# Rounded and remainder weights in one buffer, units in other slots, weights split first

**Profile.** How to read it: one execution, slowest core, us unless ns; L and a number is a source line. 1 busy time by engine, 2 the same in 40 slices (tenths; PEclk the granted TensorE clock), 3 DMA queues, 4 the chain that set the end, 5 groups by cost and what they waited for, 6 DMA issues and landing times. The chain is left out here.

```text
span 2253.1 us, 59558 instructions
## 1 busy us (share of the span) xinstructions
PE 1973.7 (88%) x23772; PEld 1479.2 (66%) x23772; DVE 1431.2 (64%) x2966; ACT 1415.9 (63%) x2495; POOL 1504.6 (67%) x1383
## 2 busy tenths in 40 slices
PE   2789998989999888899989989998998899975998
PEld 2567676666666666667666666666666676643887
DVE  4456765666665655676666666666556666546997
ACT  2466766666666666676666666666666666643665
POOL 1566676667666776777666766676666766645786
PEclk7799999999999999999999999999999999987999
DMA  4332333323333323233333233333323233201110
GB/s 140 86 83 69 81 79 89 73 68 87 93 69 86 93 60 90 65 85 79 90 72 81 77 90 74 81 93 74 83 68 97 65 87 72 49 1 57 38 47 29
DMA packets 170025, 168.87 MB, mean 75 GB/s; under 512 B 88054, under 2 KB 110838, under 8 KB 169500
## 3 DMA queue, kind: packets, MB, share of 16 engines
q1 hardware_dynamic: 169708, 165.01, 29.3%
q0 software_dynamic: 48, 0.13, 0.1%
HBM read 63.33 MB, written 17.83 MB: 36 GB/s over the span
## 5 line engine op out<-in xcount | busy, mean ns | idle before, releaser
L596 POOL TENSOR_SCALAR probs<-probs,rinv 128x1024 f32<-128x1024 f32 x512 | 615.0, 1203 | 581.8 <-DVE rinv L913 579.0
L906 DVE CUSTOM_DVE_ANT_0 s_ps<-s_ps,mask_bias 128x1024 f32<-128x1024 f32 x512 | 629.9, 1230 | 402.1 <-PE s_ps L689 389.7
L844 ACT ACTIVATE probs<-s_ps,low 128x1024 f32<-128x1024 f32 x512 | 568.6, 1111 | 2.4 <-DVE low L906 2.4
L704 PE MATMUL m_ps<-pt,v_sb 128*64 128x512 f32 x2048 | 475.5, 607 | 0.9 <-DVE pt L875 0.9
L875 DVE COPY pt<-t_ps 128x512 f32<-128x512 f32 x512 | 350.2, 684 | 111.3 <-PE t_ps L672 99.2
L672 PEld LDWEIGHTS t_ps<-ident,probs 64*128 64x128 f32 x8192 | 327.9, 143 | 129.3 <-issue 121.0
L672 PE MATMUL t_ps<-ident,probs 64*128 64x64 f32 x8192 | 359.8, 228 | 22.4 <-DVE pt L875 18.1
L815 ACT ACTIVATE pt<-t_ps 128x512 f32<-128x512 f32 x512 | 305.9, 597 | 81.9 <-PE m_ps L704 54.8
L634 PE MATMUL m_ps<-ctx_hi,wk_hi 64*128 64x256 f32 x1024 | 178.6, 327 | 177.4 <-DMA wk_lo<-wk_lo 171.1
L704 PEld LDWEIGHTS m_ps<-pt,v_sb 128*64 128x64 f32 x2048 | 138.1, 139 | 271.7 <-issue 271.6
L794 ACT ACTIVATE unit_raw<-m_ps 128x512 f32<-128x512 f32 x192 | 114.7, 597 | 295.6 <-PE m_ps L634 295.6
(11 more groups left out here) (149 smaller groups left out, 4867.6 us busy)
## 6 DMA issues: line engine op xcount, KB each, us to landing
q_hi<-q_hi SPq DMA_DIRECT2D x128, 128.0 KB, 2.4
q_lo<-q_lo SPq DMA_DIRECT2D x128, 128.0 KB, 2.4
raw_w<-in_wq SPq DMA_DIRECT2D x32, 256.0 KB, 3.1
raw_w<-in_wk SPq DMA_DIRECT2D x32, 256.0 KB, 2.7
wq_hi<-wq_hi SPq DMA_DIRECT2D x64, 128.0 KB, 2.4
wq_lo<-wq_lo SPq DMA_DIRECT2D x64, 128.0 KB, 2.4
raw_in<-in_ctxT SPq DMA_DIRECT2D x32, 256.0 KB, 4.0
raw_w<-in_wv SPq DMA_DIRECT2D x32, 256.0 KB, 3.0
```

The source lines that it names most:

```text
L596: pool.tensor_scalar(tile, tile, rinv[:, t:t + 1], 1.0, ALU.mult, ALU.mult).then_inc(normed, 1)
L704: last = pe.matmul(out, now[:, g, 2 * j + r], chunk, start=j == 0, stop=j == QT - 1)
L844: act.activation(probs[:, t % (2 * QT)], s_ps[:, t % 2], ACT.Exp, bias=low[:, t:t + 1], scale=-1.0, accum_out=rowsum[:, t:t + 1]).then_inc ...
L906: dve.tensor_tensor_reduce(out=tile, in0=tile, in1=bias, scale=1.0, scalar=LARGEST, op0=ALU.add, op1=ALU.min, accum_out=low[:, s:s + 1]).t ...
```

**Starting point.**

| what | value |
|---|---|
| median of 3 runs | 2249.96 us (2249.0 to 2253.41) |
| profiled execution, its own time | 2255.51 us |
| profiled execution, span | 2253.1 us |
| TensorE matmul busy | 1973.7 us (88%) |
| GpSimd / VectorE / ScalarE busy | 67% / 64% / 63% |
| mean granted TensorE clock | 0.938 of full speed |

**Task.**

```python
def xattn(x, context, mask, Wq, Wkv, Wout, b_out):
    q = x @ Wq.T
    k, v = split(context @ Wkv.T, 2)
    # in heads: 16 x 64
    sim = einsum('bhid,bhjd->bhij', q, k) * 64 ** -0.5
    sim = where(mask, sim, -max)
    out = einsum('bhij,bhjd->bhid', softmax(sim), v)
    return out @ Wout.T + b_out

x = x + xattn(layernorm(x), ctx, mask, Wq, Wkv, Wout, b_out)
x = x + ffn(layernorm(x))
```

**Patch.** The hi and lo halves of the query, key and value weights and of the queries become parts of one buffer each, and one transfer copies both; the key weights' copy goes from 16 transfers to 4, that of the query weights, the value weights and a query unit from 4 to 2. Some units move to other slots: first key unit of the next step from 9 to 11, value units from 15 (step before), 0, 5, 7 to 0, 5, 7, 9, output units from 11 and 12 to 12 and 15. The output weights' split moves from slot 15 to slot 1 of the next step. In a slot GpSimd now does a weight split ahead of the normalisation, and a value split behind it as before. The loop has one iteration more, for the last output unit.

```diff
-UNITS = {0: ("v", 0, 1), 1: ("q", 0, 1), 3: ("k", 0, 2), 4: ("k", 0, 3), 5: ("v", 0, 2), 7: ("v", 0, 3),
-         8: ("q", 1, 0), 9: ("k", 1, 0), 11: ("o", -1, 0), 12: ("o", -1, 1), 13: ("k", 1, 1), 15: ("v", 1, 0)}
+UNITS = {0: ("v", 0, 0), 1: ("q", 0, 1), 3: ("k", 0, 2), 4: ("k", 0, 3), 5: ("v", 0, 1), 7: ("v", 0, 2),
+         8: ("q", 1, 0), 9: ("v", 0, 3), 11: ("k", 1, 0), 12: ("o", -1, 0), 13: ("k", 1, 1), 15: ("o", -1, 1)}
...
-JOBS = {0: [("us", -1, 0)], 2: [("wq", 1, 0)], 5: [("wk", 1, 0)], 8: [("us", -1, 1)], 10: [("wv", 1, 0)],
-        15: [("wo", 0, 0)]}
+WEIGHT_SPLITS = {1: ("wo", -1, 0), 2: ("wq", 1, 0), 5: ("wk", 1, 0), 10: ("wv", 1, 0)}
+VALUE_SPLITS = {0: ("us", -1, 0), 8: ("us", -1, 1)}
...
-    for n in range(-1, STEPS + 1):
+    for n in range(-1, STEPS + 2):
...
-        wk_hi, wk_lo = (sb(f"wk_{x}", [P, CHUNKS, QUAD * DH], F32R) for x in ("hi", "lo"))
+        wk_both = sb("wk_both", [P, HALVES, 2, DC, QUAD * DH], F32R)
+        wk_hi, wk_lo = wk_both[:, :, 0], wk_both[:, :, 1]
...
-                hi, lo = {"wq": (wq_hi, wq_lo), "wk": (wk_hi, wk_lo), "wv": (wv_hi, wv_lo)}[kind]
+                w = {"wq": wq_both, "wk": wk_both, "wv": wv_both}[kind]
                 wait_step(sp, split[kind], at, 2, 4)
-                for w in (hi, lo):
-                    for t in range(HALVES):
-                        own, other = slice(t * DH, (t + 1) * DH), slice((1 - t) * DH, (2 - t) * DH)
-                        if kind != "wk":
-                            sp.dma_start(w[own, DC:CHUNKS].bitcast(F32), w[other, 0:DC].bitcast(F32))\
+                for t in range(HALVES):
+                    own, other = slice(t * DH, (t + 1) * DH), slice((1 - t) * DH, (2 - t) * DH)
+                    if kind != "wk":
+                        sp.dma_start(w[own, 1].bitcast(F32), w[other, 0].bitcast(F32))\
+                            .then_inc(doubled[kind], 16)
+                    else:
+                        to = w[own, 1].rearrange("p x c (a h d) -> p (x c a) h d", a=PAIR, h=2)
+                        src = w[other, 0].rearrange("p x c (a h d) -> p (x c a) h d", a=PAIR, h=2)
+                        for h in range(2):
+                            sp.dma_start(to[:, :, h].bitcast(F32), src[:, :, 1 - h].bitcast(F32))\
                                 .then_inc(doubled[kind], 16)
-                        else:
-                            to = w[own, DC:CHUNKS].rearrange("p c (a h d) -> p c a h d", a=PAIR, h=2)
-                            src = w[other, 0:DC].rearrange("p c (a h d) -> p c a h d", a=PAIR, h=2)
-                            for h in range(2):
-                                for c in range(DC):
-                                    sp.dma_start(to[:, c, :, h].bitcast(F32), src[:, c, :, 1 - h].bitcast(F32))\
-                                        .then_inc(doubled[kind], 16)
...
             def body(at):
                 b, q = at
                 for s in range(SLOTS):
+                    if s in WEIGHT_SPLITS and has_job(at, *WEIGHT_SPLITS[s][:2]):
+                        split_weights(at, *WEIGHT_SPLITS[s])
...
-                    jobs = [j for j in JOBS.get(s, []) if has_job(at, j[0], j[1])]
-                    for kind, dn, m in jobs:
-                        before_split(at, kind, dn, m)
...
+                    if s in VALUE_SPLITS and has_job(at, *VALUE_SPLITS[s][:2]):
+                        split_values(at, *VALUE_SPLITS[s])
```

More of the change, by code:

```diff
@@ L317, in attention_stage @@
         xn_hi, xn_lo = (sb(f"xn_{x}", [P, CHUNKS, TOKENS], F32R) for x in ("hi", "lo"))
-        wq_hi, wq_lo = (sb(f"wq_{x}", [P, CHUNKS, QUAD * DH], F32R) for x in ("hi", "lo"))
-        wk_hi, wk_lo = (sb(f"wk_{x}", [P, CHUNKS, QUAD * DH], F32R) for x in ("hi", "lo"))
-        wv_hi, wv_lo = (sb(f"wv_{x}", [P, CHUNKS, QUAD * DH], F32R) for x in ("hi", "lo"))
+        wq_both = sb("wq_both", [P, HALVES, 2, DC, QUAD * DH], F32R)
+        wq_hi, wq_lo = wq_both[:, :, 0], wq_both[:, :, 1]
+        wk_both = sb("wk_both", [P, HALVES, 2, DC, QUAD * DH], F32R)
+        wk_hi, wk_lo = wk_both[:, :, 0], wk_both[:, :, 1]
+        wv_both = sb("wv_both", [P, HALVES, 2, DC, QUAD * DH], F32R)
+        wv_hi, wv_lo = wv_both[:, :, 0], wv_both[:, :, 1]
         wo_hi, wo_lo = (sb(f"wo_{x}", [P, PAIR, D], F32R) for x in ("hi", "lo"))
-        q_hi, q_lo = (sb(f"q_{x}", [P, PAIR, 2, NQ], F32R) for x in ("hi", "lo"))
+        q_both = sb("q_both", [P, 2, PAIR, 2, NQ], F32R)
+        q_hi, q_lo = q_both[:, 0], q_both[:, 1]
         k_hi, k_lo = (sb(f"k_{x}", [P, QUAD, 512], F32R) for x in ("hi", "lo"))
@@ L480, in double_queries @@
                 wait_step(sp, done["q"], at, PAIR, PAIR * dn + m + 1)
[L481 to L484, removed]
+                for t in range(HALVES):
+                    own, other = slice(t * DH, (t + 1) * DH), slice((1 - t) * DH, (2 - t) * DH)
+                    sp.dma_start(q_both[own, :, m, 1].bitcast(F32), q_both[other, :, m, 0].bitcast(F32))\
+                        .then_inc(q_copied[m], 16)
             def body(at):
                 b, q = at
+                if step(at) > STEPS:
+                    return
                 for kind, m in TILES_IN[:RAW]:
@@ L506, in body @@
                     double_queries(at, 0, 1)
-                double_weights(at, "wq")
                 for kind, m in TILES_IN[RAW:2 * RAW]:
                     load_tile_in(at, kind, m)
+                double_weights(at, "wq")
                 load_weights(at, "wv", 1)
@@ L531, in operands @@
                 return u_raw[:, m], u_hi[:, m], u_lo[:, m]
-            hi, lo = {"wq": (wq_hi, wq_lo), "wk": (wk_hi, wk_lo), "wv": (wv_hi, wv_lo), "wo": (wo_hi, wo_lo)}[kind]
-            return raw_w[:, WEIGHTS.index(kind) % 2].rearrange("p (c n) -> p c n", c=DC), hi[:, 0:DC], lo[:, 0:DC]
+            hi, lo = {"wq": (wq_hi[:, 0], wq_lo[:, 0]), "wk": (wk_hi[:, 0], wk_lo[:, 0]),
+                      "wv": (wv_hi[:, 0], wv_lo[:, 0]), "wo": (wo_hi, wo_lo)}[kind]
+            return raw_w[:, WEIGHTS.index(kind) % 2].rearrange("p (c n) -> p c n", c=DC), hi[:], lo[:]
         def tile_operands(kind, m):
@@ L558, in _, with round_and_rest, split_weights, split_values @@
             pool.wait_ge(half_set, 1)
[L560 to L568, removed]
-                wait_step(pool, loaded[kind], at, 16, 16 * (dn + 1))
[L570 to L577, removed]
+            def round_and_rest(at, kind, dn, m):
+                src, hi, lo = operands((kind, dn, m))
+                if is_first(at):
+                    wait_split(pool, at, kind, dn, 2 * m)
+                pool.tensor_scalar(hi, src, 1.0, 1.0, ALU.mult, ALU.mult).then_inc(split[kind], 1)
+                if not is_first(at):
+                    wait_split(pool, at, kind, dn, 2 * m + 1)
+                    pool.tensor_tensor(lo, src, hi.bitcast(F32), ALU.subtract).then_inc(split[kind], 1)
+            def split_weights(at, kind, dn, m):
+                wait_step(pool, loaded[kind], at, 16, 16 * (dn + 1))
+                reader = kind[1]
+                wait_step(pool, unit[reader], at, PER_QUAD[reader], PER_QUAD[reader] * dn)
+                round_and_rest(at, kind, dn, m)
+            def split_values(at, kind, dn, m):
+                wait_step(pool, u_ready, at, QUAD, QUAD * dn + 2 * (m + 1))
+                wait_step(pool, u_half_ready, at, QUAD, QUAD * dn + 2 * (m + 1))
+                pool.tensor_tensor(u_raw[:, m], u_raw[:, m], u_half[:], ALU.add).then_inc(u_summed, 1)
+                wait_step(pool, u_summed, at, PAIR, PAIR * dn + m + 1)
+                if m == 0:
+                    wait_step(pool, unit["o"], at, PER_QUAD["o"], PER_QUAD["o"] * dn)
+                round_and_rest(at, kind, dn, m)
             def body(at):
@@ L642, in project @@
                                          lambda t: m_ps[:, t, 0:KEYS].rearrange("p (a k) -> p a k", a=2),
-                                         lambda w: w[:, c, pair * P:(pair + 1) * P],
+                                         lambda w: w[:, c // DC, c % DC, pair * P:(pair + 1) * P],
                                          lambda v: v[:, 2 * sub:2 * sub + 2, c], c == 0, c == CHUNKS - 1)
@@ L647, in project @@
                         last = in_halves(wq_hi, wq_lo, xn_hi, xn_lo, lambda t: m_ps[:, t, 0:TOKENS],
-                                         lambda w: w[:, c, m * P:(m + 1) * P], lambda v: v[:, c],
+                                         lambda w: w[:, c // DC, c % DC, m * P:(m + 1) * P], lambda v: v[:, c],
                                          c == 0, c == CHUNKS - 1)
@@ L652, in project @@
                         last = in_halves(ctx_hi, ctx_lo, wv_hi, wv_lo, lambda t: m_ps[:, t, 0:D],
-                                         lambda w: w[:, m, c], lambda v: v[:, c], c == 0, c == CHUNKS - 1)
+                                         lambda w: w[:, m, c], lambda v: v[:, c // DC, c % DC], c == 0, c == CHUNKS - 1)
                 else:
@@ L681, in score @@
                     if g % 2 == 0:
```

(13 more changed lines are left out.)

**Effect.** Change in run time: -9.7%.

The change took the kernel from 2249.66 to 2032.97 us (medians of four runs each; 2024.74 to 2035.28 after). The ratio is 0.9027, with a 95% interval of 0.8999 to 0.9055.

The account below looks back on a forecast made before the run. TensorE was taken to bound attention, stopped by the key weights' copy. Waits of 171 us plus 32 x 1.7 us of low clock made 225 us off (2025); about 20 and 2 or 3 us back gave 2045 us, between 2018 and 2105.

Parts of the forecast that it names:

- TensorE sets the time, and its one large stop is the copy of the key weights: Attention: each of 32 steps, the first key projection waits for the key weights' remainder half, 171.1 us, up to 6.7 each.
- The copy is late because of sixteen issues of 607 ns in a row behind the split: SyncE issues sixteen key-weight transfers after GpSimd's split, 9.7 us; four would take about 2.4 us.
- Issues and slots together exceed the wait, so it goes altogether: Key projection: over 7 us from issues plus two slots from the move, against a 5.3 us wait, which should vanish.
- The low clock goes with the stop: 32 x 1.7 us = 54 us: TensorE behind each stop: clock 0.51 for 2.5 us and 0.76 for 2 us, about 1.7 us lost a step, recovered.
- Halving the other copies' issues brings nothing directly: Query, value and other weight copies: on no TensorE wait of size, so fewer issues bring no direct gain.
- About 20 us given back, since the output weights' split falls into GpSimd's full stretch: Early in a step, GpSimd busy 9.57 of 10 us: normalised rows may reach transposes late, about 20 us lost.
- Sum: Whole kernel: 171 + 32 x 1.7 = 225 us off, giving 2025; about 20 and 2 or 3 us back.
- The strongest way to be slower: Output weights' split and later output store delay key load and GpSimd's rows; TensorE stops 8 us a step, near 2280 us.

**Why the prediction was right, and which term missed.**

Forecast were 2045 us, between 2018 and 2105, with a chance of 0.92 for faster; measured were 2032.97 us, against 2249.66 before. Point by point:

**TensorE sets the time, and its one large stop is the copy of the key weights.** Right, and this is the main cause of the outcome: the stop of 171.1 us in 32 steps is gone. After the change nothing of it shows in attention. With the merged transfers alone (old slots, old order) it was 0.2 us and the kernel took 2010.7 us; with the new order alone 0.3 us and 2054.04 us.

**The copy is late because of sixteen issues of 607 ns in a row behind the split.** Right. With twelve issues in place of sixteen, and with the splits merely put first, each worth about 2.4 us of 5.3, the wait fell to 95.1 and 89.2 us and both kernels took 2158 us. The issues then cost 641 ns each at four times the size, as supposed. The Trainium skill, "Perfetto Trace Analysis", section What "DMA-bound" means, lists as one of three limits the issuing engine's sequencer, whose track is then solid with DMA slices. The trace agrees: in one step before the change SyncE issued key weights from 1002.05 to 1013.30 us without a break. That section names large descriptors as the remedy; here the rows stayed at 64 float32, 256 bytes, and it was the smaller number of transfers that helped.

**Issues and slots together exceed the wait, so it goes altogether.** Right, with more room than needed: either part is enough alone, so the two do not add up.

**The low clock goes with the stop: 32 x 1.7 us = 54 us.** The mechanism was right and the term too small. TensorE's busy time fell by 78.1 us for the same matmuls, and the granted clock in attention is 1.00 where it was 0.95. Between the kernel before and the merged transfers alone the busy time fell by 73.1 us, 2.3 us a stop. One stop, read over 4.5 us, had stood for all 32, and it was one of the milder ones. Here are the 7 us behind it and the 7 us behind the stop of the next step, before the change; the granted clock is the third number from the end:

```profile
1014.90:1021.90 7.00, 7.00 (x59) 4.82 (x60) 2.34 (x5) 3.84 (x7) 2.45 (x3) 0.76 0.77 203
1075.79:1082.79 7.00, 7.00 (x56) 5.16 (x58) 1.90 (x4) 2.81 (x5) 0.57 (x1) 0.67 0.57 131
```

Read in this way behind 31 of the 32 stops, the clock is 0.76 to 0.80 in eight and 0.56 to 0.67 in 23, and 75 us are lost in all.

**Halving the other copies' issues brings nothing directly.** Before the change TensorE waits for none of these copies, after it only in the first step (5.3 us, the query weights); what their merging is worth by itself was not measured. But the reckoning left out who else stands in SyncE's queue behind the key weights' copy. With the new order and the old transfers the kernel took 2054.04 us, about 20 us more than with the whole change: the loads of the next batch's context stood behind the sixteen key issues, and a stop of TensorE at that place was 3.13 and not 1.03 us long. That is a cost of the key copies, which the prediction saw only through the key projection.

**About 20 us given back, since the output weights' split falls into GpSimd's full stretch.** The size was right, the path was not. The prediction had late normalised rows, which cost TensorE 2.3 us. With that split back in its old slot and all else as after, the kernel took 2008.66 us, 24 us less, and TensorE's waits for VectorE's copies of the transposes fell from 39.1 to 26.7 us. They come about in two ways. In the first step of a batch the split makes GpSimd's root for the next row of x late; VectorE waits for it, its copy of the transposes comes late, and TensorE stops 1.13 us: 7.9 us over seven batches, and none with the split back. In the last step of a batch the split delays the query remainder, on which SyncE waits before it issues the query copy and, in order behind it, the context load. ScalarE and VectorE then split that late, VectorE's copy of the transposes is late, and TensorE stops: 11.3 us over seven batches, and 4.7 us with the split back. Normalising the row of x a slot later took only the first kind of stop away, TensorE waited some 8 us longer for the row itself, and the time stayed at 2029.49 us.

**Sum.** Named were 225 us off and 20 to 23 us back, about 205 in all; measured were 217 between the medians and 230 between the profiled executions. In the latter the standing time came out as summed (171 - 20 = 151 us against 152.1) and the clock's term was 24 us short. The give-back's 20 us match as a size only, since they came by other ways than foreseen. That the medians lie nearer to the forecast is no merit of it either: both profiled executions are off their medians, by 6 and 8 us in opposite directions.

**The strongest way to be slower** was that TensorE would stop elsewhere by 8 us a step. It did stop elsewhere, at three or four places in a batch, but by 1 to 2 us each.

**What to carry to other kernels.**

When a copy ends the wait, count the issues behind its last input as a chain of their own: a row of sixteen 0.6 us issues, cut to four (and the other copies halved), took 241 us off the time here, and 2.4 us a step off either end of the chain took 94 us off the time. Parts of a change that lift the same wait do not add; test them singly, for one may carry a cost (here 24 us for one split moved by two slots). In a queue that is issued in order, a semaphore that comes late for one transfer delays every load behind it, also for readers that have nothing to do with the engine that was late.

**What the runs showed of the hardware.**

A stop of TensorE costs more than its length, and not in proportion to it. Over the 7 us behind a stop the granted clock was 0.56 to 0.67 in 23 of 31 steps of the kernel before (stops of 3.7 to 6.7 us) and 0.76 to 0.80 in the other eight, among them stops of 5.6 us. With the weights split first the stops were 3.3 us on average, and behind 21 of 26 of them the clock was 0.76 to 0.80 over 7 us. So shortening the stops by two fifths took only about a quarter off what each cost in matmul time (2.3 against 1.6 to 1.7 us).

VectorE's small normalisation of a row of x slowed where it began behind the start of GpSimd's normalisation. After the change it begins just as GpSimd goes from the root to the next normalisation, lies beside GpSimd's work for its whole length all 32 times, and takes 1152 ns (median). With the merged transfers alone 22 of the 32 began 0.19 us before that normalisation of GpSimd and took about 398 ns; eight began some 0.12 us behind its start and took 1149 to 1155 ns. The Trainium skill, "GPSIMD Engine Reference", section 1. Specifications, says that the two engines share SBUF interfaces and contend with some VectorE instructions. The traces agree for this one, by a factor of 2.9, though the size changes with what runs beside it: a slot later the same row took from 408 to 2177 ns.

Transfers landed later after the change, and not only those that had grown: the query weights' copies took 4.8 us at 256 KB each, against 2.4 us at 128 KB before, and the load of the query weights, 256 KB in both kernels, 5.5 us against 3.1. TensorE did not wait for these copies beyond the first step. Why the unchanged loads took longer was not tried.
